# Four transposes, one behind each of the first four wide products

**Trace summary.** How to read it: one execution, slowest core, us unless ns; L and a number is a source line. 1 busy time by engine, 2 the same in 40 slices (tenths; PEclk the granted TensorE clock), 3 DMA queues, 4 the chain that set the end, 5 groups by cost and what they waited for, 6 DMA issues and landing times.

```text
span 656.3 us, 14737 instructions
## 1 busy us (share of the span) xinstructions
PE 638.7 (97%) x4272; PEld 590.3 (90%) x4272; DVE 554.9 (85%) x2190; ACT 509.6 (78%) x1220; POOL 214.5 (33%) x476
## 2 busy tenths in 40 slices
PE   7799999999999999999999999999999999999995
PEld 7589999999999999999999999999999999999874
DVE  3678888888888888888888888888888888888874
ACT  3587888888888878788888888887878888888762
POOL 3442333233233233233323323323323322332340
PEclk8999999999999999999999999999999999999998
DMA  6212322321222222222232232223122223222101
GB/s 184 65 49 82 96 73 74 96 80 64 96 84 70 86 96 64 80 96 71 73 96 80 64 96 82 68 90 95 64 81 96 67 77 96 79 65 81 37 29 49
DMA packets 54442, 52.03 MB, mean 79 GB/s; under 512 B 3731, under 2 KB 54422, under 8 KB 54422
## 3 DMA queue, kind: packets, MB, share of 16 engines
q1 hardware_dynamic: 54422, 51.79, 25.0%
HBM read 35.00 MB, written 16.78 MB: 79 GB/s over the span
## 4 chain that ended last, share of the span: by engine, by line
PE 93%; ACT 2%; DVE 1%; POOL 1%; SPq 1%; DMA 1%; issue 1%; POOLq 0%; DVEq 0%; ACTq 0%
PE DD L586 17%; PE DD L596 14%; PE A L586 14%; PE CC L586 9%; PE DD L591 9%; PE T L601 8%; PE A L591 7%; PE CC L591 5%; PE A L702 4%; PE A L721 2%; PE T L662 2%; PE CC L731 1%; PE T L609 1%; DMA bk_f<-w_bk_dram 1%; POOL rstd L309 1%
## 5 line engine op out<-in xcount | busy, mean ns | idle before, releaser
L289 POOL TENSOR_TENSOR vareps<-mv,eps_c 128x4 f32<-128x4 f32 x68 | 13.6, 200 | 318.7 <-DVE mv L501 318.7
L586 PE MATMUL DD<-w_hi,h_hi 128*128 128x512 f32 x256 | 106.8, 417 | 0.0
L325 POOL TENSOR_TENSOR p_lo<-p2s,p_hi 128x512 fp32r<-128x512 f32 x64 | 76.6, 1197 | 77.6 <-DVE alpha L545 77.6
L586 PE MATMUL DD<-w_lo,h_hi 128*128 128x512 f32 x256 | 100.9, 394 | 0.0
L586 PE MATMUL A<-w_hi,h_hi 128*128 128x384 f32 x256 | 92.7, 362 | 0.0
L371 ACT ACTIVATE qkvs<-A 128x768 f32<-128x768 f32 x64 | 52.1, 813 | 45.5 <-PE A L591 45.5
L586 PE MATMUL A<-w_lo,h_hi 128*128 128x384 f32 x256 | 86.9, 340 | 0.0
L591 PE MATMUL DD<-w_hi,h_lo 128*128 128x512 f32 x256 | 80.7, 396 | 0.0
L601 PE MATMUL T<-ident,xn 128*128 128x128 f32 x512 | 76.9, 273 | 1.2 <-ACT xn L398 1.0
L398 ACT ACTIVATE xn<-x1s,nmr,rstd 128x256 f32<-128x256 f32 x128 | 71.6, 627 | 3.3 <-POOL nmr L318 3.3
L601 PEld LDWEIGHTS T<-ident,xn 128*128 128x128 f32 x512 | 61.5, 141 | 11.6 <-issue 2.7
(11 more groups left out here) (98 smaller groups left out, 1840.7 us busy)
## 6 DMA issues: line engine op xcount, KB each, us to landing
xs<-x_dram SPq DMA_DIRECT2D x64, 256.0 KB, 2.6
adjs<-adj_dram SPq DMA_DIRECT2D x64, 256.0 KB, 2.6
out_dram<-x1s SPq DMA_DIRECT2D x64, 256.0 KB, 2.2
w_f<-w_wk_dram SPq DMA_DIRECT2D x3, 256.0 KB, 5.3
w_f<-wv_t_dram SPq DMA_DIRECT2D x1, 256.0 KB, 4.3
wvt_f<-w1v_t_dram SPq DMA_DIRECT2D x1, 256.0 KB
w_f<-wqk_t_dram SPq DMA_DIRECT2D x1, 128.0 KB, 2.6
aw_f<-w_aw_dram SPq DMA_DIRECT2D x1, 2.0 KB
```

The costliest lines, as they stand in the source:

```text
L325: pool.tensor_tensor(out=p2_lo[:, :, :], in0=p2s[:, :, 0:D], in1=p2_hi[:, :, :].bitcast(F32), op=ALU.subtract).then_inc(p2_lo_ready, 1)
L586: nc.tensor.matmul(out_, h_hi[:, c, g], w[:, c], start=(c == 0 and n == 0), stop=False)
```

**Timings so far.**

- median of three runs: 658.17 us (657.68 to 658.86)
- the profiled execution, and its span: 658.15 us, 656.3 us
- TensorE busy: 638.7 us (97%)
- TensorE's granted clock, mean: 0.993
- VectorE busy: 554.9 us (85%)
- ScalarE busy: 509.6 us (78%)
- GpSimd busy: 214.5 us (33%)
- mean DMA rate: 79 GB/s

**Computes.**

```python
h = jnp.maximum(_layernorm(x), 0.0)
x = x + softmax(sum(q k^T / 8 * adj, -1), over nodes) * v      # q, k, v = h W_qk, h W_v
h = jnp.maximum(_layernorm(x), 0.0)
# attention weights alpha from h Wv, row-normalized to T
x = x + relu(h W0 + b0 + T h W1 + b1 + T T h W2 + b2)          # W0, W1, W2 = Wk[0..2]
```

**Patch.** The four transposes of `xn0` leave their place ahead of the transpose of `wcol`. In the steps that have the W0 | W1 products, each stands behind one of the first four of the six products of graph 0; the wait for `xn0_ready` now stands ahead of these products. The order of the products stays as it was.

```diff
-                if st.has(1) and not st.filling:
-                    transpose_xn0(st)
                 if st.has(0):
...
                     nc.tensor.transpose(CC[:, 1, 0:N], wcol[:, :], ident[:, :]).then_inc(wt_done, 1)
                 if st.has(-3):
 
+                    turned = []
+                    if st.has(1) and not st.filling:
+                        pe.wait_ge(xn0_ready, st.done(1))
+                        turned = [(c, g) for c in range(C) for g in range(G)]
                     for g in range(G):
                         if st.has(-4):
                             pe.wait_ge(hb_ready[g], st.done(-4))
-                        weigh_hi(DD[:, g], g, h1_hi, w01_hi, w01_lo)
-                        weigh_lo(DD[:, g], g, h1_lo, w01_hi, stop=False)
+                        for n, (c, h, w) in enumerate([(0, h1_hi, w01_hi), (0, h1_hi, w01_lo), (1, h1_hi, w01_hi),
+                                                       (1, h1_hi, w01_lo), (0, h1_lo, w01_hi), (1, h1_lo, w01_hi)]):
+                            nc.tensor.matmul(DD[:, g], h[:, c, g], w[:, c], start=(n == 0), stop=False)
+                            if g == 0 and n < len(turned):
+                                tc, tg = turned[n]
+                                last = nc.tensor.transpose(T0h[:, tc, tg], xn0[:, tg, tc * P:(tc + 1) * P], ident[:, :])
+                                if n == len(turned) - 1:
+                                    last.then_inc(tr0_done, 1)
+                elif st.has(1) and not st.filling:
+                    transpose_xn0(st)
```

**Outcome.** Slower: a run takes 2.6% more time than it did.

| | before | after |
|---|---|---|
| median | 658.4 us | 675.25 us |
| range | 657.68 to 658.86 us | 674.08 to 676.49 us |
| span of the profiled execution | 656.3 us | 672.2 us |
| mean granted clock | 0.993 | 0.995 |
| TensorE busy | 97% | 98% |

The ratio is 1.0257, with a 95% interval of 1.0235 to 1.0279: the kernel is slower by 2.6%. (The length of a step is the spacing of the same instruction in neighbouring steps. After the change three steps of four take 10.00 us and the fourth takes 9.95, 9.985 on average.) In 60 steps 0.285 us more make 17.1 us, which is the whole difference of 16.9 us. The clock is the same, so the time is in the steps.

The account below looks back on a forecast made before the run. The prediction took TensorE to bound the kernel, with no idle time to lose. New waits of about 0.15 and 0.15 to 0.2 us, about 0.33 us in each of 60 steps, add 20 us: 677 us, between 663 and 687.

Parts of the forecast that it names:

- TensorE bounds the steady steps: Steady steps: TensorE, busy 97% of the span, follows itself, so a step lengthens by any new wait on it.
- single transposes would be no cheaper than the block: Transposes of xn0: four together take 0.44 us, 0.11 each; interleaved with wide products they should add up to the same.
- the first wait: First wide product, whose weights need hb of group 0 from VectorE: about 0.15 us of new wait in each step.
- the second wait: Step's end: the late last transpose delays h0_hi and xn1 on ScalarE, so TensorE loads xn1 0.15 to 0.2 us later.
- The sum, 20 us in 60 steps: Both new waits on TensorE together: about 0.33 us in each of the 60 steps with transposes and products, 20 us.
- The way to 645 us: Transposes behind wide products at half of 0.11 us, saving 0.22 us a step, both handovers just in time; faster: chance 0.07.

**Why the prediction was right in its sum and off in its two terms.**

The main cause: with the four transposes gone from ahead of it, the first wide product asks for its weights before VectorE has read the old contents of DD into hb, and TensorE stands still for 0.23 us in every step; its load starts 0.12 us after hb ends. With all four transposes put behind the first product together, so that this wait is there and xn1 is in time, the kernel took 670.17 us against 657.56, 12.6 us more; the whole change cost 16.9. The second cause is the late last transpose, which delays what ScalarE makes of the four (h0_hi) and, behind that, its operation xn1, which TensorE needs at the start of the next step: the load that follows there, for the products in A, comes 0.08 us later on average than before. With three transposes back in their place and only the last one late, behind the fourth product, that delay was the same 0.08 us, and the kernel took 660.6 us, 3.0 more than before, as the products around the single transpose took 0.03 us a step less. With two transposes ahead and two alone behind the first two products, neither delay is there and the kernel took 656.27 us.

- The prediction said that TensorE bounds the steady steps, so that any new wait on it lengthens the step. It does: a step went from 9.70 to 9.985 us.
- It said that single transposes would be no cheaper than the block. The trace shows 0.34 to 0.35 us for a wide product and a transpose, 0.235 + 0.11. With two ahead and two alone the kernel took 656.27 us, so they are no dearer either. The one place where a transpose came cheaper, by 0.03 us, is the single one behind the fourth product. The Trainium skill ("TensorE: Matmul & The Clock Gate", section LDWEIGHTS) puts a weight load, in ns, at its number of columns divided by 1.2, so an estimated 107 ns for 128 columns. The trace's record of a transpose's load is longer, 0.14 us, but in the block of four these loads start 0.109 us apart, which agrees. Whether it is the load or the transpose's own stream that sets the 0.11, no run here tells apart.
- It put the first wait at about 0.15 us. That term was too small: it is 0.23 us in the trace, and the run that has this wait and no late xn1 lost 0.21 us a step. The step that was mis-sized is the handover from VectorE to TensorE: it let the load start 0.02 to 0.07 us after hb ends, and it starts 0.12 after.
- It put the second wait, that for xn1, at 0.15 to 0.2 us. That term was too large: it cost 0.08 us a step. The load of xn1 is indeed 0.21 to 0.27 us late, as said. But lateness of a load was counted as lateness of the stream. Before the change the load of xn1 began 0.235 us ahead of the transposes that use it, under a wide product, and most of the delay is taken from that lead: the load for A behind it is 0.03 to 0.09 us late. At the first wait the load leads its product by 0.03 us only, and the stream loses the whole 0.23.
- The sum, 20 us in 60 steps, came out at 17 because one term was 0.08 us too small and the other some 0.1 us too large. The mechanism was right, but that the forecast of 677 us lies so near to 675.25 is partly luck.
- The way to 645 us (half-price transposes and both handovers just in time) failed in both its conditions: a product and a transpose take 0.34 to 0.35 us, and both loads were late.

What stays open: with hb of the first graph cut to 32 of 256 columns, which ends it 0.23 us sooner, the kernel took 668.24 us and not some 664. In the steps outside the loop the wait went altogether; in the loop 0.105 us of delay stayed on average at the same load, without hb as its reason. So of the 0.23 us only some 0.125 would come back in the loop if hb were faster. The change also moved the wait for the input of the transposes (`xn0_ready`) to just ahead of these products; in the loop a register operation of that wait (0.03 us) and the semaphore instruction behind it (0.05 us) run between the load ahead and the late one; outside the loop the first is missing and the second runs earlier. That they are the reason is likely and not shown.

**What to carry to other kernels.**

Moving work behind a wait uses up the slack that this work gave to whoever is waited for: before moving a block, read how long ago the next operand was ready (here 0.33 us), take off what the handover needs (the load came 0.12 us behind hb), and compare it with the length of the block (0.44 us). Do the same for whoever waits on the block's last instruction. Where two engines are tightly interleaved, move only as much as the slack allows: two of the four transposes moved cost nothing, four cost 2.6%. And on TensorE look for pauses in the loading of weights, as the matmul records show 100% either way; size them by the starts of the loads and by the length of a step, and not by the busy share, which was 91.66% at 9.74 us a step with the last transpose alone late and 91.87% at 9.91 us with all four behind the first product.

**What the runs showed that was not expected.**

- The handover into TensorE isn't one number. In the changed kernel the load of xn1 started 0.11 to 0.12 us after xn1 ended in 50 steps, and 0.05 us after it in 13. The 50 are those in which TensorE's queue has a semaphore instruction of its own (EVENT_SEMAPHORE, 0.05 us) between the two, and the table of waits gives them as "issue"; in the 13 there is none, and the table names xn1. The load that waits for hb has such an instruction in 59 steps, and starts 0.12 us after hb in them.
- A late load isn't a late matmul: 0.21 to 0.27 us at the load of xn1 came to 0.03 to 0.09 us at the load behind it.
- With the short hb the straight-line steps took 9.78 us and the same steps in the loop 9.81 to 9.95, while in all the other kernels both are alike. GpSimd's power for rstd also grew there, from 1.01 to 1.26 us in most steps, inside and outside of the loop, so it isn't what tells the two apart.
